# Table products in place of gathers for the first group, operand classes built ahead, merged weight terms in fewer operations

**Trace summary.** The page is one execution under the profiler, slowest core; times in us unless marked ns, Lnnn a source line. Parts: engine busy times, 40 slices in busy tenths (PEclk is TensorE's granted clock), DMA queues, the critical chain, the costliest instruction groups (busy, mean ns, idle before and its releaser), DMA issues.

```text
span 156.6 us, 5360 instructions
## 1 busy us (share of the span) xinstructions
PE 134.8 (86%) x2258; PEld 120.4 (77%) x2258; DVE 106.4 (68%) x413; ACT 69.1 (44%) x189; POOL 93.7 (60%) x100
## 2 busy tenths in 40 slices
PE   6426999999479859798899999799979989899994
PEld 6314666799379849798888899687979878789992
DVE  7889665998998999379928945996995696000000
ACT  1121888950715872250455900245660134690042
POOL 3778787777778777777777777777777400000000
PEclk9965999999956999999999999999999999999999
DMA  5996341100000431000111431001322000032000
GB/s 121 388 330 168 125 124 26 17 13 13 15 17 13 78 74 29 13 13 13 19 15 17 89 76 16 13 17 20 55 61 64 13 0 6 4 75 62 4 0 5
DMA packets 8544, 8.68 MB, mean 55 GB/s; under 512 B 3128, under 2 KB 7650, under 8 KB 8340
## 3 DMA queue, kind: packets, MB, share of 16 engines
q1 hardware_dynamic: 5028, 6.78, 15.0%
q0 software_dynamic: 2944, 1.51, 6.3%
q10 hardware_dynamic: 548, 0.04, 0.2%
HBM read 7.28 MB, written 1.04 MB: 53 GB/s over the span
## 4 chain that ended last, share of the span: by engine, by line
PE 62%; POOL 16%; issue 7%; ACT 7%; DVE 3%; DMA 3%
POOL emb L330 16%; PE h2y L697 16%; PE ring L658 10%; PE h2y L702 8%; PE ring L666 6%; PE h2y L753 5%; PE ring L681 3%; PE ring L659 3%; PE ring L690 2%; PE h1p L744 2%; DMA emb<-in_tbl,idx 2%; PE h1p L745 2%; PE ring L667 2%; DMA idx<-in_ids 1%; DVE l L530 1%
## 5 line engine op out<-in xcount | busy, mean ns | idle before, releaser
L330 POOL DMA_INDIRECT emb<-in_tbl,idx x92 | 92.8, 1009 | 29.4 <-issue 27.7
L697 PE MATMUL h2y<-t_in,v_in 128*128 128x128 f32 x208 | 24.6, 277 | 1.1 <-ACT v_in L835 0.8
L697 PEld LDWEIGHTS h2y<-t_in,v_in 128*128 128x128 f32 x208 | 23.6, 192 | 1.7 <-ACT v_in L835 1.1
L658 PE MATMUL ring<-r,l 64*64 64x52 f32 x512 | 20.6, 239 | 4.2 <-DVE l L530 3.4
L658 PEld LDWEIGHTS ring<-r,l 64*64 64x64 f32 x512 | 18.8, 153 | 6.9 <-DVE l L530 3.6
L861 ACT COPY t_in<-ring 128x416 f32<-128x416 f32 x32 | 15.4, 539 | 14.3 <-PE ring L659 14.3
L659 PE MATMUL ring<-r,l 64*64 64x52 f32 x512 | 20.8, 239 | 0.0
L623 PE MATMUL ring<-w1s,w2t 128*128 128x352 f32 x52 | 17.1, 492 | 4.0 <-DVE w1s L384 4.0
L659 PEld LDWEIGHTS ring<-r,l 64*64 64x64 f32 x512 | 19.0, 153 | 0.1
L623 PEld LDWEIGHTS ring<-w1s,w2t 128*128 128x128 f32 x52 | 10.6, 205 | 10.1 <-DVE w1s L384 4.1
L530 DVE TENSOR_TENSOR l<-sg_a,l 128x192 f32<-128x192 f32 (+5 forms) x72 | 15.9, 302 | 0.1
(11 more groups left out here) (133 smaller groups left out, 221.8 us busy)
## 6 DMA issues: line engine op xcount, KB each, us to landing
w2t<-in_L_rec_W SPq DMA_DIRECT2D x1, 1664.0 KB, 7.3
emb<-in_tbl,idx POOLq DMA_INDIRECT x92, 2.4
wt<-in_W_top SPq DMA_DIRECT2D x2, 512.0 KB, 8.0
octet<-in_octet_ids SPq DMA_DIRECT2D x1, 750.0 KB
gram_scratch<-t_in SPq DMA_DIRECT2D x4, 169.0 KB
gram<-gram_scratch SPq DMA_DIRECT2D x4, 126.0 KB
small_tbl<-in_tbl SPq DMA_DIRECT2D x4, 125.0 KB
w<-in_L_rec_W SPq DMA_DIRECT2D x1, 338.0 KB, 7.6
```

The costliest lines, as they stand in the source:

```text
L330: pool.indirect_dma_start(out=emb[:, g, f * K:(f + 1) * K], out_offset=None, in_=a[f"tbl_{f}"][:, :], in_offset=bass.IndirectOffsetOnAxis( ...
L658: pe.matmul(banks[h][0:HALF, s], l[r, t, 0:HALF], fields, start=True, stop=True)
L697: last = pe.matmul(z2p, v_in[:, j, :], t_in[:, j, :], start=(start and j == j0), stop=(stop and j == j1 - 1))
```

**Starting point.**

| what | value |
|---|---|
| median of 3 runs | 159.23 us (158.17 to 161.68) |
| the profiled execution | 158.45 us, its span 156.6 us |
| busy in the span | PE 134.8 us, DVE 106.4, POOL 93.7, ACT 69.1 |
| mean granted clock of PE | 0.956 of 2.4 GHz |
| records | 5360 instructions |

**Task.**

```python
e = stack([tbl_f[ids[:, f]] for f in range(26)], axis=1)        # 512 x 26 x 32
x1 = einsum('bik,bjk,hij->bhk', e, e, W1) + b1                   # 128 maps
x2 = einsum('bik,bjk,hij->bhk', x1, e, W2) + b2
z = concatenate([x1, x2], axis=1).sum(-1)                        # 512 x 256
h = relu(concatenate([z, dense_ctx], 1) @ W_top1 + b_top1)       # 272 -> 512
h = relu(h @ W_top2 + b_top2)                                    # 512 -> 256
y = h @ W_top3                                                   # 512 x 1
```

**Patch.** Fields 13, 17, 18 and 22 (1000 rows each, all in part 1) are added to the fields that can be looked up, and the pairs that are looked up are listed by group: for group 0 (13, 17) and (18, 22), for group 1 (3, 5) and (13, 17), for groups 2 and 3 as before (3, 5) and (8, 10). So group 0 has 22 gathers in place of 26, 13 in part 0, 7 in part 1 and 2 in part 2; group 1 has as many as before, 11 in part 0 and 9 in part 1.

The octet ids come in two pieces: those of group 0's two pairs (250 KB) with the one-hot step for them ahead of `split_wt1c`, the other six pairs (750 KB) behind it. SP's transfers are put in another order. `mixed_terms` and `own_terms` copy the squares of a class or a quarter with one or two instructions (`own_squares`) and add the cross terms of a class with one. `build_a` of all groups now builds both quarters' cross products (`A_WHOLE`); `build_b` does six of its products before part 2. ACT fills `R` for groups 0 and 1 (`R_ACT`).

```diff
-WARM_CTX, WARM_T = 9, 38
+WARM_CTX, WARM_T = 9, 14
-OH = (3, 5, 8, 10)
-OH_G = 1
-A_WHOLE = (0, 3)
+OH = (3, 5, 8, 10, 13, 17, 18, 22)
+OH_PAIRS = ((0, 13, 17), (0, 18, 22), (1, 3, 5), (1, 13, 17), (2, 3, 5), (2, 8, 10), (3, 3, 5), (3, 8, 10))
+A_WHOLE = (0, 1, 2, 3)
+R_ACT = (0, 1)
+OH_FIRST, OH_FIRST_AT = 2, 18
...
# SP
             sp.dma_start(w1[:, :, :], a["L0_rec_W1"]).then_inc(w1_in, 16)
-            sp.dma_start(wt1[:, :, :], a["W_top1"][0:2 * P, :].rearrange("(c p) n -> p c n", p=P)).then_inc(wt_in, 16)
+            sp.dma_start(octet[0:OR, 0:OH_FIRST, :, :], a["octet_ids"][:, 0:OH_FIRST, :, :]).then_inc(octet_first, 16)
+            sp.dma_start(place_in[:, :, :], a["place_ids"]).then_inc(place_loaded, 16)
+            load_tables(OH_B, small_b_in)
             for s in range(SLOTS):
                 sp.dma_start(wt1c_in[s * CTX:(s + 1) * CTX, :], a["W_top1"][2 * P:2 * P + CTX, :]).then_inc(wt1c_loaded, 16)
+            sp.dma_start(octet[0:OR, OH_FIRST:NP, :, :], a["octet_ids"][:, OH_FIRST:NP, :, :]).then_inc(octet_rest, 16)
+            load_tables(OH_A, small_a_in)
+            sp.dma_start(wt1[:, :, :], a["W_top1"][0:2 * P, :].rearrange("(c p) n -> p c n", p=P)).then_inc(wt_in, 16)
             sp.dma_start(wt2[:, :, :], a["W_top2"].rearrange("(c p) n -> p c n", p=P)).then_inc(wt_in, 16)
-            sp.dma_start(octet[0:OR, :, :], a["octet_ids"]).then_inc(octet_in, 16)
-            sp.dma_start(place_in[:, :, :], a["place_ids"]).then_inc(place_loaded, 16)
-            for i, f in enumerate(OH):
-                sp.dma_start(small_tbl[0:OR, i, :], a[f"tbl_{f}"].rearrange("(r a) d -> r (a d)", a=OCT)).then_inc(small_in, 16)
...
# DVE, merged weights
+            def own_squares(dst, x, first, n, width, by_row):
+                flat = mix[:, :, :].rearrange("p x m -> p (x m)")
+                others = dst.shape[1]
+                step, j_step = (MIX + width, 1) if by_row else (MIX + 1, width)
+                base = x * MIX + first
+                whole = n if base + n * step <= NF * MIX else n - 1
+                src = flat[:, base:base + whole * step].rearrange("p (q m) -> p q m", m=step)
+                dve.tensor_copy(dst[:, :, 0:whole].rearrange("p j q -> p q j"), src[:, :, 0:(others - 1) * j_step + 1:j_step])
...
-                for p in range(NH):
-                    dve.tensor_copy(vcol(c, js, p, 1).rearrange("p j o -> p (j o)"), m(p, 1, p, 1).rearrange("p a b j -> p (a b j)"))
+                own_squares(vcol(c, js, 0, NH), c * NH, NX if c == 0 else 0, NH, NH, c == 0)
...
-                for p in range(Q1):
-                    last = sums(vcol(c, slice(0, NH), ACR + p * Q2, Q2).rearrange("p j (x q) -> p x q j", x=1), p, 1, Q1, Q2)
-                last.then_inc(vh_mixed, 1)
+                sums(vcol(c, slice(0, NH), ACR, NX).rearrange("p j (x q) -> p x q j", x=Q1),
+                     0, Q1, Q1, Q2).then_inc(vh_mixed, 1)
...
# DVE, the order
-            split_wt1c()
             one_hot()
+            split_wt1c()
+            one_hot_rest()
             build_a(0)
+            pick(0)
+            build_b(0)
             mixed_terms(0)
             add_unmixed(0)
-            pick(1, 0)
-            build_b(0)
             mixed_terms(1)
...
# PE
             for n in range(EARLY):
                 prepare(n)
-            look_up(1)
+                if n == at[("mix", OH_FIRST_AT, 1)]:
+                    look_up(0)
+            look_up(1, 0, 1)
             keep_warm(WARM_T, bank_of("t", 3), bank_free("t", 3))
...
-            for n in range(EARLY, LATE):
+            for n in range(EARLY, LATER):
                 prepare(n)
             z_group(0, True)
...
# ACT, group 1
+            fill_r(1, 0)
             z_copy(0, (0, 1))
             def group(g):
+                if g in R_ACT:
+                    fill_r(g, 1)
                 relu1(g - 1)
+                if g in R_ACT:
+                    fill_r(g, 2)
                 relu2(g - 1)
```

More of the change, by code:

```diff
@@ L235, in picks @@
         def picks(g):
-            return [("oh", (g - OH_G) * 2 + k) for k in range(2)] if OH_G <= g < G else []
+            return [("oh", n) for n, pair in enumerate(OH_PAIRS) if pair[0] == g]
         turns += [("pre", n) for n in range(EARLY, LATE)]
@@ L261, in pick_bank, with picked_of @@
         def pick_bank(g, n):
-            return [h1p, h2y][n][:, :, :].rearrange("p m b -> p (m b)") if g == 1 else bank_of("oh", n)[:, :]
+            if g > 1:
+                return bank_of("oh", n)[:, :]
+            return [h1p, h2y, h1p, h1p][n][:, :, :].rearrange("p m b -> p (m b)")
         h1_tail = [bank[:, 0:P] for bank in ring if bank is not bank_of("z1", G - 1)] + [sg[0][:, 0:P]]
         MIX_OUT = [at[("mix", NH - 1, 1)] + 1, at[("mix", NF - 1, 1)] + 1]
+        def picked_of(g, f):
+            return any(pair[0] == g and f in pair[1:] for pair in OH_PAIRS)
         def rows_of(g, f0, f1):
-            return sum(not (g >= OH_G and f in OH) for f in range(f0, f1))
+            return sum(not picked_of(g, f) for f in range(f0, f1))
         def lc(c, col, n):
@@ L501, in take_part @@
                 dve.wait_ge(gathered[g][part], 16 * rows_of(g, f0, f1))
-                if part == 0 and picks(g):
-                    dve.wait_ge(picked_out, picks(g)[-1][1] + 1)
+                own = [n for kind, n in picks(g) if f0 <= OH_PAIRS[n][1] < f1]
+                if own:
+                    dve.wait_ge(picked_out, own[-1] + 1)
                 dve.transpose(sgt[c][:, :, o:o + w].rearrange("p t f -> p f t"),
@@ L511, in fill_r @@
             def fill_r(g, part):
-                if g == 0:
+                if g > 0 and part == 0:
+                    dve.wait_ge(t_done, TB * g)
+                if g in R_ACT:
                     return
@@ L548, in build_b @@
                 fill_r(g, 1)
-                if g == 0:
-                    pick(1, 1)
+                dve.wait_ge(singles_out, 3 * g + 2)
+                products(1, inner[:Q1 - 1])
                 take_part(g, 2)
@@ L553, in build_b @@
                 squares(1)
-                products(1, inner).then_inc(pairs, 1)
+                products(1, inner[Q1 - 1:]).then_inc(pairs, 1)
                 fill_r(g, 2)
@@ L587, in _ @@
             own_terms(1)
-            for g in range(1, G):
+            pick(1, 0, 1)
+            build_a(1)
+            pick(1, 1)
+            build_b(1)
+            for g in range(2, G):
+                pick(g)
                 build_a(g)
                 build_b(g)
-                pick(g + 1)
         @block.tensor
@@ L668, in t_block, with look_up @@
                 last.then_inc(t_done, 1)
-            def look_up(g, ks=(0, 1)):
-                for kind, n in [p for p in picks(g) if p[1] % 2 in ks]:
+            def look_up(g, first=0, end=NP):
+                for kind, n in picks(g)[first:end]:
                     if n == 0:
                         pe.wait_ge(onehot_ready, 1)
-                        pe.wait_ge(small_in, 16 * len(OH))
+                        pe.wait_ge(small_b_in, 16 * len(OH_B))
+                    if n == OH_FIRST:
+                        pe.wait_ge(onehot_ready, 2)
+                        pe.wait_ge(small_a_in, 16 * len(OH_A))
+                    if g == 1:
+                        pe.wait_ge(picked_out, n)
                     if g > 1:
@@ L836, in take_out, with fill_r @@
                 last.then_inc(pre_out, 1)
-            def fill_r(part):
+            def fill_r(g, part):
                 f0, f1 = PARTS[part]
@@ L852, in _ @@
             for part in range(len(PARTS)):
-                fill_r(part)
+                fill_r(0, part)
             act.wait_ge(kb_ready, 1)
```

100 lines of the change are left out of this document (58 added, 42 removed).

**Predicted.** Bound: when PE may start group 1, plus a PE-bound tail from 77.68 to 156.6. PE offers 5.45 us, the gathers 5.7; with 0.15 off, 5.3 from the profiled 158.45 gives 153.1 us, range 151.9 to 156.8.

**Outcome.** Run time went down by 3.5%.

The changed kernel takes 152.98 us (median of 4 runs, 151.98 to 153.6) against 158.70 for the kernel before beside it: a ratio of 0.965, interval 0.955 to 0.975. Measured once more with the last experiments: 153.16 (6 runs, 152.05 to 154.28), ratio 0.965 (0.957 to 0.973). The forecast was 153.1, and "faster". The profiled execution took 151.98, with a span of 150.2; the one of before, on which the sum was made, took 158.45.

What follows compares the result with a forecast made beforehand.

Steps and rivals of the forecast that it cites:

- T(1): Start of group 1's product block on PE: claimed to move 5.45 us forward, from 77.68 to 72.2.
- S: When DVE starts group 0: taken as 25.9 us, bounds 25.3 and 27.0, set by narrow octet transfers; before, 25.33.
- merged terms: DVE's merged-weight copies and cross sums in fewer, longer instructions: 2.7 us saved up to `vh_ready` 3, bounds 0 and 4.1.
- T(0): Start of group 0's first product block on PE: 39.1 by DVE, 39.3 by PE, a tie; before, 44.18.
- one of the signs that the prediction had named as wrong: In DVE's timeline: a wait of over 1 us for the second octet piece would show the forecast wrong.
- rival 2: Narrow transfer queue decides: DVE starts group 0 at 27.0, 154.2 us; with SP's issue delayed too, 156.2; chance 0.12.
- PE after `vh_ready` 3: PE's transposes, `across`, `inner` halves, gram and added look-up: 14.2 us, ending at 66.7 with handoffs, against 72.15 before.
- Rival 4: PE's clock falls while it waits for group 0's merged weights after T(0): costs 3.4 us, 156.5; chance 0.12.
- Rival 1: POOL decides: gathers held under DVE's long cross sums, two more stretches of 1.1 us each, 155.0; chance 0.13.
- Rival 3: Merged terms on DVE gain nothing because of strided reads: the 2.7 us come back, 155.8; chance 0.06.
- rival 5: ScalarE's queue: relu1(0) stands behind a group 1 fill awaiting late gathers; slower, 162 us or more; chance 0.05.
- The tail: PE-bound stretch from T(1) to the span's end, 77.68 to 156.6 before, taken over unchanged in the sum.

Runs made afterwards that it cites:

- first execution: The first profiled execution of the unaltered changed kernel: 151.98 us, span 150.2.
- second execution: The unaltered changed kernel profiled again in the later job: 153.87 us in this execution, median of that job 153.16.
- short terms: Against the changed kernel, merged-weight terms go back to 26 + 26 short copies and 14 cross sums: 156.37 us.
- the early issue: Against the changed kernel, SP issues the second octet piece ahead of the wt1c transfers, and VectorE runs split_wt1c behind build_a(0): 155.55 us.
- two more gathers: Against the changed kernel, group 3's fields 8 and 10 are gathered instead of looked up, 90 gathers in place of 88: 153.77 us.
- ScalarE fills group 3: Against the changed kernel, ScalarE also fills R for group 3, in VectorE's place: 152.62 us.
- the 128 rows: Against the changed kernel, both octet transfers carry 128 rows in place of 125, the last three never read: 151.25 us, ratio 0.951.
- terms before part 1: Against the changed kernel, mixed_terms(0) and add_unmixed(0) stand between build_a(0) and pick(0) again on VectorE: 157.23 us.
- no warm-up: Against the changed kernel, the 14 warm-up products ahead of group 0's first product block on TensorE are left out: 154.34 us.
- 128 rows and fills of group 3: Against the changed kernel, octet transfers of 128 rows together with ScalarE filling R for group 3: 150.59 us.

**Why the prediction came out as it did.**

The number held, and the chain of reasons with it: T(1) follows `vh_ready` 3 at 19.3 us in eight of thirteen traces. But two terms were off and cancelled, the gathers gained more than was put on them, and the clock fell in a form that no rival had.

| step | forecast | first execution | second |
|---|---|---|---|
| S | 25.9 (25.3 to 27.0) | 26.90 | 27.62 |
| S to `vh_ready` 3 | 26.3 | 26.26 | 26.33 |
| merged terms | 2.7 | 2.70 (short terms) | |
| T(0) | 39.1 to 39.3 | 40.64 | 43.74 |
| `vh_ready` 3 to the end of PE's last `inner` | 14.5 | 13.75 | 15.2 |
| T(1) | 72.2 | 72.44 | 74.71 |
| T(1) to the end of the span | 78.9 | 77.8 | 77.4 |
| last gather earlier by | 5.0 | 7.04 | |

*S.* The mechanism was right (the narrow queue), its pace not. Between 9.1 us, when `w` had landed (issued at 1.79, 7.3 to landing), and 24.97 the 250 + 500 + 750 KB of narrow bytes and 256 KB of wt1c passed: 1.80 MB in 15.9 us, 113 GB/s, an estimate that lets none of them pass before 9.1. I took a value nearer to the 144 of one window than to the 107 of another; the slow end was right, and the other execution lies beyond it. The estimate of 145 for five engines was too fast as well, and the 152.5 drawn from it left out that the gathers offered only 5.7 (152.8). The wait of 2.31 for this piece is one of the signs that the prediction had named as wrong; here it meant a late S, not another limit. That SP's own issue would delay it (rival 2) is refuted by the early issue.

*Merged terms.* 2.70 for 2.7, by parts: copies 2.3 (forecast 2.1), cross sums 0.4 (forecast 0.6). L431 was too good a neighbour for the cross sums: 1.18 a piece, not 1.05.

*PE after `vh_ready` 3.* From 53.16 to 66.91 are 13.75. I had taken over 3.14 and 3.11 from the chain of before; the same products take 2.90 and 2.92 where nothing interrupts them. This 0.75 made good most of the 1.0 of S, and so T(1) is only 0.24 off.

*T(0).* It came 1.4 late, 1.0 by S. It was free, as assumed: the copies of v_ac on ScalarE end at 53.35, level with `vh_ready` 3, but they start from VectorE's vh_ac and not from T(0). A T(0) at 42.3, 1.7 later, still cost T(1) nothing (two more gathers, ScalarE fills group 3); the 43.74 of the second execution did.

*Rival 4, the clock.* Given 0.12 and 156.5. What happened is another form of it: not TensorE's pauses for weights after T(0), but its pause ahead of the look-up, where the look-up and the warm-up then run at 1.2 GHz. It cost T(1) about 1.5 us and not 3.4 in the second execution, and was not there in the first; in two kernels with the same head a shorter fall cost nothing. The forecast of 153.1 lies between the two bunches, 0.6 above the upper end of the one and 0.5 under the lower end of the other; that the median fits so well is partly luck.

*Rival 1, POOL.* It didn't decide in the changed kernel, since the gathers were held for less than before, not for more: the last gather came 7.04 earlier, 5.0 by the four that are gone and 2.0 by holds. The merged cross sums did hold a gather, as the rival says, but for less than a whole sum: the one that began at 43.73, under the first of them, took 1.75 in place of 0.95. But the statement that both limits lie within 0.3 of each other was right, as two more gathers showed (+2.7 of span), and the 128 rows, where T(1) gained 1.74 and the span 0.9.

*Rival 3* fell with the short terms, *rival 5* with the trace: ScalarE's second fill of group 1 ended 0.61 before relu1 began.

*The tail* wasn't rigid: 77.8 after T(1) in place of 78.9. T(2) to T(3) took 25.5 (97.95 to 123.45); before it was 26.7, and its chain has a pause of 0.82 there for which the profile names no cause. This 1.1 is the difference between the 153.1 forecast and the 151.98 of the first execution.

**What to carry to other kernels.**

Before an edit is priced at its own work, look at what stands inside the waits: an operation in a wait is free until it is moved out or the wait goes, and then it costs its full length (3.2 and 2.0 us here), and at times more through the pause that it makes on the next engine (0.5 and nothing). A low clock on an engine costs only what its thread lacks in slack: see first whether that thread ends last. When two threads end within half a microsecond of each other, price both and expect the next gain to be cut off by the other; here 1.74 became 0.9; that moving both gives the rest back could not be told from the noise. Time from a row that contains gaps is not the time of the operation without them.

**What was not expected of the chip.**

Three rows more, never read, made a transfer land 6.9 us after its issue in place of 10.9, and the transfers behind it issue faster. Issuing a transfer 5.4 us earlier brought its landing forward by 0.1.

PE's chain has pauses of 0.5 to 1.7 us inside the T blocks ("issue", nothing that the profile shows): at least one in T(3) of every kernel here, in four also one in T(1) (short terms, terms before part 1, no warm-up, 128 rows and fills of group 3), and in the kernel before one in T(2). These are of the changed kernel and of the short terms:

```profile
129.46 1.43 issue
```

```profile
83.58 1.05 issue
```

Their cause stays open; no run here was made for it. Differences of a microsecond between single profiled executions are therefore no evidence unless the place in the trace is known.
